# Raw values of V's first half in 64 transfers of whole rows, with borrowed places and a two-block layout

## What was changed

In the first stage a row of V takes eight transfers of 128x2048 integers (1 MB, whole rows) in place of sixteen of 128x1024. The instructions on VectorE keep their size of 128x1024; they take the two halves of a transfer. The transfers go to five places of 1 MB: the two halves of `wq_sb`, two in the columns 512 to 1023 of `vt0` (which rows 4 to 7 fill), and x's buffer. Rows 0 to 3 use the first four places in turn; rows 4 to 7 use the two of `wq_sb` and x's buffer. For that, `vt0` is laid in two blocks of 512 columns, each with both parts, in place of two parts of 1024 columns. A place is refilled when both halves have been used. The weight of row r + 1 is asked for behind the fifth transfer of row r. The load of the ninth x block moves from behind the eighth block's transposes (near position 55) to position 131, behind the last term; the store of the adapters' split matrix (`a_parts`) moves from position 15.5 to 129.5. The second half's loads keep 512 KB and four slots, and the first of them waits for the last term of the first half. Two paths that were unused (x turned by DMA) are dropped.

```diff
-        vt0 = sb("vt0", [P, 2, KB, HALF], F16)
+        vt0 = sb("vt0", [P, HALF // TILE, 2, KB, TILE], F16)
...
+        vt0_rest = vt0[:, 1].rearrange("p s k o -> p (s k o)").bitcast(I32)
+        whole_places = [wq_sb[:, 0:2, :].rearrange("p s c -> p (s c)"), wq_sb[:, 2:4, :].rearrange("p s c -> p (s c)"),
+                        vt0_rest[:, 0:D], vt0_rest[:, D:2 * D], x_nat[:].bitcast(I32)]
...
-        X_LAST_AT = 152
+        X_LOAD_AT, X_LAST_AT = 131, 152
...
-        A_STEPS = (... (14, "a_lo"), (15.5, "a_out"))
+        A_STEPS = (... (14, "a_lo"), (129.5, "a_out"))
...
+        def whole_place(piece):
+
+            if piece < WHOLE_ROWS * ADAPTERS:
+                return piece % 4
+            return (0, 1, X_PLACE)[(piece - WHOLE_ROWS * ADAPTERS) % 3]
+
+        def whole_uses(piece):
+
+            return [n for n in range(piece) if whole_place(n) == whole_place(piece)]
+
+        def v_columns(half, part, ks, o, size):
+
+            if half:
+                return vt1[:, part, ks, o:o + size]
+            return vt0[:, o // TILE, part, ks, o % TILE:o % TILE + size]
...
-            AHEAD = 10
+            AHEAD = 5
+
+            def load_whole(r, adapters):
+                for a in adapters:
+                    piece = r * ADAPTERS + a
+                    place = whole_place(piece)
+                    earlier = whole_uses(piece)
+                    if earlier:
+                        sp.wait_ge(wq_used, 2 * (earlier[-1] + 1))
+                    elif place == X_PLACE:
+                        sp.wait_ge(tr_done, first_group["x_turn", FIRST - 1] + GROUPS)
+                    sp.dma_start(whole_places[place], wq_v[a, r]).then_inc(whole_in[place], 16)
...
-                    if not (isinstance(r, int) and r * PIECES + n < WQ_SLOTS):
-                        sp.wait_ge(wq_used, r * PIECES + n - WQ_SLOTS + 1)
...
+                    used = max(ROWS * PIECES, r * PIECES + n - WQ_SLOTS + 1)
+                    sp.wait_ge(wq_used, used)
...
             load_weight(0, v_nat[:], None)
-            load_wq(0, range(WQ_SLOTS))
             for r in range(ROWS):
-                load_wq(r, range(WQ_SLOTS if r == 0 else 0, AHEAD))
+                load_whole(r, range(AHEAD))
                 if r < ROWS - 1:
                     load_weight(r + 1, v_nat[:] if r % 2 else v_other,
                                 first_group["v_turn", r - 1] + GROUPS if r else None)
-                load_wq(r, range(AHEAD, PIECES))
+                load_whole(r, range(AHEAD, ADAPTERS))
...
+                elif kind == "x_load":
+                    act.wait_ge(wq_used, ROWS * PIECES)
+                    load_x(FIRST)
...
-                    dve.wait_ge(wq_in[n % WQ_SLOTS], 16 * (r * (PIECES // WQ_SLOTS) + n // WQ_SLOTS + 1))
+                    if r < ROWS:
+                        piece = r * ADAPTERS + a
+                        place = whole_place(piece)
+                        dve.wait_ge(whole_in[place], 16 * (len(whole_uses(piece)) + 1))
+                        whole = whole_places[place][:, h * PIECE:(h + 1) * PIECE]
...
-                    dve.scalar_tensor_tensor(dst, wq_sb[:, n % WQ_SLOTS, :], coef[:, 0, a:a + 1], dst,
+                    dve.scalar_tensor_tensor(dst, whole, coef[:, 0, a:a + 1], dst,
```

More of the change, by code:

```diff
@@ L42, in build_program @@
     WQ_SLOTS = 4
+    WHOLE_ROWS = 4
     GROUP = 4
@@ L77, in sem @@
             return ctx.enter_context(nc.semaphore(name))
-        vt0 = sb("vt0", [P, 2, KB, HALF], F16)
+        vt0 = sb("vt0", [P, HALF // TILE, 2, KB, TILE], F16)
         half1 = sb("half1", [P, 2 * KB * HALF], F16)
         vt1 = half1[:].rearrange("p (s k o) -> p s k o", s=2, k=KB)
-        vt = [vt0, vt1]
         space = half1[:].bitcast(F32)
@@ L102, in build_program @@
         wq_sb = sb("wq_sb", [P, WQ_SLOTS, PIECE], I32)
-        t_parts_v = vt0[:].rearrange("p s k o -> p (s k o)").rearrange("p (t s k o) -> p t s k o", t=4, s=2, k=KB // 2)
+        vt0_rest = vt0[:, 1].rearrange("p s k o -> p (s k o)").bitcast(I32)
+        whole_places = [wq_sb[:, 0:2, :].rearrange("p s c -> p (s c)"), wq_sb[:, 2:4, :].rearrange("p s c -> p (s c)"),
+                        vt0_rest[:, 0:D], vt0_rest[:, D:2 * D], x_nat[:].bitcast(I32)]
+        t_parts_v = vt0[:].rearrange("p c s k o -> p (c s k o)").rearrange("p (t s k o) -> p t s k o", t=4, s=2, k=KB // 2)
         wq_f16 = wq_sb[:].rearrange("p s c -> p (s c)").bitcast(F16)
@@ L127, in build_program @@
         junk = xf[:, 3].bitcast(BF16)
-        x_high = xf[:].rearrange("p n c -> p (n c)").bitcast(F16)[:, 0:D]
-        def tiles_first(v):
-            return v.rearrange("p (k c) -> p k c", k=KB)
         g_st = sb("g_st", [STACK, OUTS], BF16)
@@ L139, in build_program @@
         diag = sb("diag", [P, P], F32)
-        x_low = sb("x_low", [P, D], F16)
         t_lo = sb("t_lo", [P, RANK], F32)
@@ L184, in build_program @@
         wq_in = [sem(f"wq_in{s}") for s in range(WQ_SLOTS)]
+        whole_in = [sem(f"whole_in{s}") for s in range(len(whole_places))]
         ident_ok, bq_ok, bqt_ok = map(sem, ("ident_ok", "bq_ok", "bqt_ok"))
@@ L192, in build_program @@
         x_abs, x_scale, x_scaled = map(sem, ("x_abs", "x_scale", "x_scaled"))
-        x_lo_ok = sem("x_lo_ok")
-        xt_in = [sem("xt_in0"), sem("xt_in1")]
         tr_done, hi_done, tr_free = map(sem, ("tr_done", "hi_done", "tr_free"))
@@ L227, in build_program @@
         B_STEPS = ((2, "b_abs"), (3.5, "b_scale"), (4, "b_turn"), (8.5, "b_lo"), (9, "b_out"), (11.5, "b_load"))
-        A_STEPS = ((3, "a_abs"), (3.5, "a_sum"), (6, "a_scale"), (6.5, "a_spread"), (8, "a_scaled"), (10, "a_hi"), (14, "a_lo"), (15.5, "a_out"))
+        A_STEPS = ((3, "a_abs"), (3.5, "a_sum"), (6, "a_scale"), (6.5, "a_spread"), (8, "a_scaled"), (10, "a_hi"), (14, "a_lo"), (129.5, "a_out"))
         X_STEPS = ((0, "x_abs"), (1.8, "x_scale"), (2.25, "x_scaled"), (3.69, "x_turn"), (6.75, "x_lo"))
@@ L248, in build_program @@
             place(KEEP_AT + KEEP_EVERY * q, ((0, "keep"),), q)
+        place(X_LOAD_AT, ((0, "x_load"),), FIRST)
         place(X_LAST_AT, X_STEPS, FIRST)
@@ L265, in build_program @@
         assert count == SETUP_GROUPS
+        X_PLACE = len(whole_places) - 1
+        def whole_place(piece):
[8 more added lines that the diff above has]
+            return vt0[:, o // TILE, part, ks, o % TILE:o % TILE + size]
         FB = FIRST // PER_BATCH
@@ L271, in build_program @@
         MAIN_N0 = STEPS * FIRST
-        BY_DMA = ()
         ROW_SLOTS = SLOTS // ROWS
@@ L282, in row_slot @@
             return max(0, ROW_SLOTS * i + at)
-        def early(j):
-            return j - 1 in BY_DMA and j >= 2
         def x_steps(j):
-            if not 1 <= j < MAIN:
-                return []
             late = 2 * (j - 1)
[L293 to L297, removed]
+            return [(late, 0.1, "x_abs"), (late, 6.5, "x_pow2"), (late, 7, "x_scaled")] if 1 <= j < MAIN else []
         main_steps = [[] for _ in range(SLOTS)]
@@ L304, in build_program @@
             main_steps[2 * j].append((8.5, "tt", j))
-            if j + 1 < MAIN and j + 1 not in BY_DMA:
+            if j + 1 < MAIN:
                 for m, at in enumerate(X_TURN_AT):
@@ L325, in x_landed @@
         def x_landed(eng, j):
-            if j in BY_DMA:
-                eng.wait_ge(xt_in[j % 2], 32 * sum(n % 2 == j % 2 for n in BY_DMA if n <= j))
-            elif j == 0:
+            if j == 0:
                 eng.wait_ge(tr_free, TR_BANKS + SETUP_GROUPS)
@@ L404, in load_wq @@
                     a, h = n // 2, n % 2
-                    if not (isinstance(r, int) and r * PIECES + n < WQ_SLOTS):
-                        sp.wait_ge(wq_used, r * PIECES + n - WQ_SLOTS + 1)
-                    sp.dma_start(wq_sb[:, n % WQ_SLOTS, :],
-                                 wq_v[a, bass.ds(r, 1), :, h * PIECE:(h + 1) * PIECE].rearrange(
-                                     "r p i -> (r p) i")).then_inc(wq_in[n % WQ_SLOTS], 16)
+                    used = max(ROWS * PIECES, r * PIECES + n - WQ_SLOTS + 1)
+                    sp.wait_ge(wq_used, used)
+                    slot = n % WQ_SLOTS
+                    sp.dma_start(wq_sb[:, slot, :],
+                                 wq_v[a, r, :, h * PIECE:(h + 1) * PIECE]).then_inc(wq_in[slot], 16)
             def load_weight(r, v, free):
@@ L435, in _ @@
                         load_weight(i[0] + 1, v_nat[:], main_group[kind, i] + 1)
[L436 to L443, removed]
             sp.wait_ge(wq_used, 2 * ROWS * PIECES)
@@ L693, in v_hi @@
                 o = (r - half * ROWS) * P
-                hi(g, bank, vt[half][:, 0, m * GROUP:(m + 1) * GROUP, bass.ds(o, P)])
+                hi(g, bank, v_columns(half, 0, slice(m * GROUP, (m + 1) * GROUP), o, P))
             def v_rows(r, first=False):
@@ L800, in _ @@
                         load_first_x(i + 2)
-                    elif i >= FIRST - 2:
+                    elif i in (FIRST - 2, FIRST):
                         load_x(i + 1)
@@ L825, in _ @@
```

(19 more changed lines are left out.)

## What the kernel has to compute

```python
def reference(x, ids, scale, wq, wscale, bq, bscale, zp, A, B, weight, bias):
    x = x + einsum('bnr,bor->bno', einsum('bni,bri->bnr', x, B[ids]), A[ids])
    dW = einsum('i,ijk->jk', scale * wscale, wq.astype(f32)) + dot(scale, zp.astype(f32))
    db = einsum('i,ij->j', scale * bscale, bq.astype(f32)) + dot(scale, zp.astype(f32))
    return x + einsum('bsi,oi->bso', x, weight + dW) + (bias + db)
# x (8, 512, 2048) f32; wq (8, 2048, 2048) int32; weight (2048, 2048) f32
```

## The kernel as it stood

| What | Value |
|---|---|
| Median of 3 runs | 1634.39 us (1630.55 to 1634.57) |
| Profiled execution, its own time | 1627.36 us |
| Its span in the trace | 1625.7 us |
| TensorE busy | 1487.9 us (92%) |
| VectorE busy | 968.2 us (60%) |
| ScalarE busy | 529.0 us (33%) |
| GpSimd busy | 371.1 us (23%) |
| Mean DMA rate over the span | 185 GB/s |
| Last term of V's first half starts | 321.6 us |
| First product of the main stage in the chain | 389.18 us |

### Profiler output for the unedited kernel

How to read it: one execution, slowest core, us unless ns; L and a number is a source line. 1 busy time by engine, 2 the same in 40 slices (tenths; PEclk the granted TensorE clock), 3 DMA queues, 4 the chain that set the end, 5 groups by cost and what they waited for, 6 DMA issues and landing times.

```text
span 1625.7 us, 22735 instructions
## 1 busy us (share of the span) xinstructions
PE 1487.9 (92%) x8946; PEld 842.4 (52%) x8946; DVE 968.2 (60%) x1578; ACT 529.0 (33%) x832; POOL 371.1 (23%) x539
## 2 busy tenths in 40 slices
PE   1336888999999999999999999999999999999996
PEld 0335777887555555555555554444444444444442
DVE  2787677713554646454545548957655666666650
ACT  1565432223435343434434331222222222222220
POOL 2024363542112111111211111111212122212111
PEclk9858999999999999999999999999999999999998
DMA  8887789974676758585766742312222222323210
GB/s 258 289 319 268 278 304 331 304 288 165 221 265 225 244 209 290 194 291 187 275 215 236 259 166 77 132 52 92 84 86 91 79 84 81 99 96 99 89 62 26
DMA packets 91434, 301.12 MB, mean 185 GB/s; under 512 B 19657, under 2 KB 23195, under 8 KB 80192
## 3 DMA queue, kind: packets, MB, share of 16 engines
q1 hardware_dynamic: 60272, 188.00, 34.5%
q10 hardware_dynamic: 14768, 70.13, 11.7%
q0 software_dynamic: 16288, 41.55, 7.2%
HBM read 226.05 MB, written 73.18 MB: 184 GB/s over the span
## 4 chain that ended last, share of the span: by engine, by line
PE 78%; DMA 9%; DVE 5%; issue 3%; ACT 3%; POOL 1%; DVEq 1%; POOLq 0%; ACTq 0%
PE acc L1394 32%; PE tr L1459 18%; PE acc L1459 13%; DMA wq_sb<-in_wq 5%; PE acc L1378 5%; PE tr L1293 4%; PE g_ps L1311 2%; DVE v_nat L985 1%; ACT xf L673 1%; PE misc L1320 1%; DVE half L985 1%; DMA half<-in_lora_a 1%; PE tr L1465 1%; DMA g_st<-bias_stack 1%; PE acc L1399 1%
## 5 line engine op out<-in xcount | busy, mean ns | idle before, releaser
L1394 PE MATMUL acc<-vt,xt 128*128 128x512 f16 x2304 | 524.3, 379 | 0.0
L1394 PEld LDWEIGHTS acc<-vt,xt 128*128 128x128 f16 x2304 | 222.4, 98 | 233.5
L985 DVE SCALAR_TENSOR_TENSOR v_nat<-wq_sb,coef,v_nat 128x1024 f32<-128x1024 int32 x192 | 239.6, 1282 | 11.4 <-DMA wq_sb<-in_wq 11.0
L536 POOL TENSOR_TENSOR out_sb<-out_sb,v_inv 128x512 f32<-128x512 f32 (+1 forms) x88 | 91.1, 1036 | 626.1 <-ACT out_sb L738 626.0
L965 DVE TENSOR_TENSOR xt<-tr,xt 128x512 f16<-128x512 f32 x104 | 71.0, 690 | 172.2 <-ACT xt L680 172.2
L637 POOL TENSOR_TENSOR xt<-xt,v_inv 128x512 f32<-128x512 f32 x56 | 70.7, 1262 | 396.2 <-ACT xt L908 395.6
L1459 PE MATMUL tr<-vt,wq_sb 128*128 128x512 f16 x672 | 149.6, 379 | 0.8 <-issue 0.8
L1459 PE MATMUL acc<-half,wq_sb 128*128 128x512 f16 x672 | 149.6, 379 | 0.0
L1378 PE MATMUL acc<-vt,half 128*128 128x256 f16 x1152 | 129.3, 273 | 1.4 <-ACT out_sb L738 1.4
L1378 PEld LDWEIGHTS acc<-vt,half 128*128 128x128 f16 x1152 | 112.0, 98 | 15.6 <-ACT out_sb L738 2.2
L738 ACT ACTIVATE out_sb<-acc,x_sc 128x512 f32<-128x512 f32 (+1 forms) x80 | 47.9, 600 | 206.6 <-PE acc L1399 124.7
(11 more groups left out here) (193 smaller groups left out, 1826.6 us busy)
## 6 DMA issues: line engine op xcount, KB each, us to landing
wq_sb<-in_wq SPq DMA_DIRECT2D x256, 512.0 KB, 5.8
x_nat<-in_x ACTq DMA_DIRECT2D x29, 1024.0 KB, 6.8
xt_parts<-xt ACTq DMA_DIRECT2D x26, 1024.0 KB
wq_sb<-xt_parts SPq DMA_DIRECT2D x42, 512.0 KB, 4.2
out<-out_sb POOLq DMA_DIRECT2D x56, 256.0 KB, 3.0
out<-xt POOLq DMA_DIRECT2D x56, 256.0 KB, 3.1
v_nat<-in_weight SPq DMA_DIRECT2D x12, 1024.0 KB, 6.0
v_nat<-xt_parts SPq DMA_DIRECT2D x14, 512.0 KB, 4.0
```

The costliest lines, as they stand in the source:

```text
L536: pool.tensor_tensor(own, own, v_inv[:, cols], ALU.mult).then_inc(out_ready, 1)
L985: dve.scalar_tensor_tensor(dst, wq_sb[:, n % WQ_SLOTS, :], coef[:, 0, a:a + 1], dst, ALU.mult, ALU.add).then_inc(wq_used, 1)
L1394: pe.matmul(bank[:], xt[:, slot, px, k, :], vt[half][:, pv, k, col:col + TILE], start=(k == 0 and s == 0), stop=False)
```

## Expected

Transfers were taken to set the first stage's pace, TensorE just behind; 7 us before 200 us and 6 us from there on made 13 us, giving 1621 us, range 1609 to 1634 at 8 in 10.

## On the chip

Run time stayed within half a per cent, down by 0.4%.

| | Before | After |
|---|---|---|
| Median, 6 runs each | 1632.85 us (1628.77 to 1635.79) | 1625.21 us (1624.73 to 1626.65) |
| Ratio, 95% interval | | 0.996 (0.9947 to 0.9974) |
| Profiled execution | 1627.36 us, span 1625.7 us | 1625.46 us, span 1623.8 us |
| Last row of V's first half summed | 322.9 us | 315.85 us |
| First product of the main stage in the chain | 389.18 us | 386.75 us |

The kernel became 0.26% to 0.53% faster. The two traces show only 1.9 us of the 7.6 us between the medians: the profiled execution of before is shorter than all 18 runs of before that were timed later (1627.69 to 1633.66 us). The place where the remaining spread of before arises is in no trace here.

The account below looks back on a forecast made before the run.

Parts of the forecast that it names:

- steadier queue: First stage: 4 MB, then 3 MB of places bridge gaps while VectorE does other work; from 312 to some 355 GB/s.
- the term for the time before 200 us: First stage before 200 us: TensorE has room, DMA engines are the limit; moved transfers and steadier queue gain 7 us.
- 2.1 MB that leave the stage: Adapters' store and ninth x block's load leave the first stage: 2.1 MB at 325 GB/s, or 6 us.
- way to a slower kernel: First stage: queue stops sooner, x's blocks and adapters land later; 2 us per row 1 to 6, 1646 us; slower 0.10.
- The term from 200 us on: First stage, 200 to 320 us: faster transfers would lose 14 us, TensorE idles only 11.7 us; 6 us counted.
- this cap: From 200 to 320 us TensorE is idle only 11.7 us, some of it on scales and transposes that stay.
- The weight behind the fifth transfer: First stage: the weight load behind the fifth transfer stops the queue sooner for the previous row's transposes; part of 1646 us case.
- What follows the stage: After the first stage: bound by TensorE, simply starts earlier, by 13 us in all.

## Looking back

### Why the prediction was right in direction and too large

The forecast was 1621 us, 13 us below the kernel before, by a steadier queue of integers in the first stage: 7 us before 200 us and 6 us from there on. The time fell by 7.6 us in the medians, from 1632.85 to 1625.21 us, ratio 0.996 (0.9947 to 0.9974). That it came to 7.6 us is in part luck: against 18 further runs of the kernel before, with a median of 1630.45 us, the gain is 5.2 us, and the profiled pair differs by 1.9 us.

**The main cause, which the prediction had right:** 4 MB and then 3 MB of places, in place of 2 MB, let the transfers run on while VectorE does other work. VectorE's waits for integers fell from 37.2 to 13.9 us, and the time between the first and the last finished row of V's first half from 256.4 to 239.7 us. The runs tell this from the other parts of the change. All places but transfers of 512 KB took 1624.71 us, as fast as the change; whole rows in only two places took 1642.18 us, ratio 1.0076 to the kernel before; the two moved transfers alone took 1628.69 us, ratio 0.9994 with an interval across 1. The first and the last of these three share the moved transfers and the size of 512 KB and differ in the places (and the layout that makes room for them): 4.0 us, with the adapters still late in the faster one.

**The step that failed** was the term for the time before 200 us. The prediction reckoned a gain of 7 us there, from 2.1 MB that leave the stage and from the steadier queue, and put what the deeper queue does to other loads at nothing. In sum there was no gain: the fourth row of V was finished at 197.0 us, where the kernel before had 195.2 us. From the first to the fourth row the change did gain 7.8 us (120.9 us against 128.7 us), but the first row was finished 9.6 us late, at 76.1 us against 66.5 us.

The late first row comes from the deeper queue at its start. By 22.6 us, when the last of the adapters' small transfers is issued, it has asked for 8 MB where the kernel before had asked for 5 MB; the adapters are in use at 44.75 us instead of 35.1 us, and VectorE and ScalarE, in their fixed order, stand behind them. With the fifth transfer and the next weight held until the adapters had landed, the first row was finished at 69.3 us and the fourth at 189.4 us, 5.8 us ahead of the kernel before, and the kernel took 1618.39 us, ratio 0.9925 (0.9912 to 0.9937): 6.8 us less than the change by the medians (5.7 us by the ratios), and 12.1 us less than the kernel before on that chip, near the forecast of 13 us. The prediction had named late adapters, but only as a part of its way to a slower kernel, without a price of their own from the rows.

The other part of that term, the 2.1 MB that left the stage, was too small to measure: with the two moved transfers alone the kernel took 1628.69 us, ratio 0.9994 (0.9982 to 1.0006). The prediction had called the DMA engines the limit before 200 us. That holds for 80 to 120 us (busy 0.90 at 325 GB/s) but not for what follows. In the kernel before (stretch, engines' busy us, clock, DMA share, GB/s):

```profile
120.00:160.00 40.00, 26.88 (x233) 22.98 (x234) 29.80 (x51) 21.18 (x38) 20.20 (x43) 0.78 0.75 264
160.00:200.00 40.00, 35.13 (x352) 31.86 (x351) 27.96 (x35) 16.88 (x32) 13.34 (x28) 0.91 0.78 277
```

The Trainium skill, "DMA: Bandwidth & Descriptors", section "Queues, rings and completion order", says that each DMA engine takes turns between the queues that have work for it, a packet at a time. The traces are in line with it, one of each kernel: with the same 8 MB asked for by 22.6 us, but in rows of 4 KB in place of 8 KB, the adapters were in use at 40.4 us instead of 44.75 us. The same page of the Trainium skill, section "Bandwidth", advises transfers of 1 MB or more. Here that made no net difference: 512 KB in the same places took 1624.71 us, 1 MB took 1625.21 us.

**The term from 200 us on** (6 us forecast) held roughly: from the fourth row's sum, 1.9 us late, to the start of the main stage, 2.4 us early, the change gained 4.3 us, and TensorE's idle time from 200 to 320 us fell from 11.7 to 4.9 us. The last row went 7.0 us ahead, but TensorE had little idle time left to give; this cap was in the prediction. In the chain of waits five tiles run back to back from 300.90 us, 4.7 us earlier than the 305.61 us of before, and in neither kernel is the last row's sum in it; 1.7 us of that lead went in one slower tile (last section). The same shows where the fifth transfer waited for the adapters: the last row was 12.8 us ahead of the kernel before, the main stage 7.2 us.

**The weight behind the fifth transfer** was feared to stop the queue sooner. It did: the sync engine waited 67.1 us for transposes up to 330 us, against 21.0 us before. In the row the weight stands where it stood, behind the tenth of sixteen pieces; with whole rows in only two places the wait was 20.1 us, so it is the depth that makes it long. Two of these waits reached the chain of waits, which had none of them before: the transfers of integers issued right behind a weight, at 93.8 and 242.6 us, stand in it with 7.07 and 8.98 us. What that cost no run shows; in all VectorE waited 13.9 us for integers. The 12 us of loss that the prediction had priced for this way didn't come.

**What follows the stage** was expected to start earlier and to take as long as before. It did: from the first product of the main stage to the end of the span it was 1236.5 us before, 1237.1 us after and 1236.1 us with the fifth transfer held for the adapters.

What stays open: the profiled pair differs by 1.9 us, the medians by 7.6 us. The kernel before varied by 7 us from run to run (1628.77 to 1635.79), the changed one by 2 us; which wait varies was in no trace.

### What to carry to other kernels

When a consumer with a fixed order also does other work, give its stream enough places to bridge the longest of these, and count bytes in places before the size of transfers, which made no net difference here. Before a queue is deepened, look at what small loads share the DMA engines at its start, and hold the prefetch back until those that others stand behind have landed: here one wait about doubled the gain. Here a lead in one engine was worth only what the next engine's fixed order had left as idle time.

### What the runs showed that was not expected

After the pause for the last `g` product's stack, a tile of TensorE took longer in the changed kernel. TensorE's timeline before (start us, us, line, op, count, idle before and releaser):

```profile
353.44 0.39 PE L1387 MATMUL acc<-g_st,t_t 99*128 99x256 bf16 x2 [1.38 <-DMA g_st<-xf]
354.29 5.42 PE L1378 MATMUL acc<-vt,half 128*128 128x256 f16 x48 [0.46 <-ACT out_sb L738]
```

And TensorE's timeline after:

```profile
349.34 0.39 PE L1383 MATMUL acc<-g_st,t_t 99*128 99x256 bf16 x2 [1.99 <-DMA g_st<-xf]
350.19 7.08 PE L1374 MATMUL acc<-vt,half 128*128 128x256 f16 x48 [0.46 <-ACT out_sb L742]
```

The granted clock of the changed kernel was 0.67 from 352 to 356 us, a mixture of the two levels of 1.2 and 2.4 GHz; in the kernel before it stayed at 1.00 there. Ahead of the fall TensorE had been idle for 1.99 and 0.46 us, in the kernel before for 1.38 and 0.46 us. This tile gave back 1.7 us of the lead. With the fifth transfer held for the adapters it also took 7.08 us, after 1.58 and 0.46 us of idle time, and with transfers of 512 KB in all places 7.08 us, after 1.55 and 0.46 us. But the length of these pauses doesn't separate the cases: with the two moved transfers alone TensorE was idle for 1.85 and 0.46 us and the tile took 5.41 us at a clock of 1.00. Nor does the deep queue: with whole rows in only two places the tile took 7.74 us, after 5.45 and 0.35 us. What made the clock fall in the one case and not in the other stays open.
